# A macaron block on one core: attention's residual of batch 0, the order of the values and the fourth tile's low part

## The diff under test

Batch 0's old rows are no longer put into PSUM by identity matmuls. The first output matmul into each of its two banks opens the bank (`start=True`), and VectorE adds the old rows in units 16 and 17 (`add_attention`), where ScalarE copied the sums. The values of tile 0 are placed between the second and the third turn, those of tile 1 ahead of the first key projection. The weighted sum of tile 3 comes after the first turn. The low part of the fourth tile is made by VectorE straight from PSUM, and ScalarE writes only its high part. The six matmuls of the values of tile 3 are cut in two, three ahead of the first scores and three behind. On ScalarE and GpSimd the first tile's copies and split come ahead of the splits of the key's and the query's weights.

```diff
@@ -654,9 +654,10 @@
                 nc.gpsimd.tensor_tensor(wv_lo[:, u, :], wv_all[:, u, :], wv_hi[:, u, :].bitcast(f32), ALU.subtract).then_inc(wv_split, 1)
+            split_rows(pool, 0)
             split_lo(pool, ("k", 0))
             split_lo(pool, ("q", 0))
-            for i in range(SB):
+            for i in range(1, SB - 1):
                 split_rows(pool, i)
@@ -769,7 +770,8 @@
             rows = xT.rearrange("p (k t) -> p k t", k=KD)
-            ins = nc.scalar.activation(xnT[:, :, i * P:(i + 1) * P], rows, ACT.Copy)
+            if s != 1 or i != SB - 1:
+                ins = nc.scalar.activation(xnT[:, :, i * P:(i + 1) * P], rows, ACT.Copy)
             if s == 1:
@@ -785,15 +787,15 @@
             root(act_e, 1, 1)
+            turned(0)
+            root(act_e, 1, 2)
             split_hi(act_e, ("k", 0))
             split_hi(act_e, ("q", 0))
-            root(act_e, 1, 2)
-            turned(0)
             turned(1)
             root(act_e, 1, 3)
-            split_hi(act_e, ("q", 1))
             turned(2)
             turned(3)
+            split_hi(act_e, ("q", 1))
 
@@ -887,7 +889,7 @@
 
-            act_e.wait_ge(wo_mm, H if i < SB else UNITS)
+            act_e.wait_ge(wo_mm, UNITS)
             nc.scalar.activation(x_sb[:, i, :], res_ps[i], ACT.Copy).then_inc(x2_copied, 1)
@@ -924,9 +926,6 @@
                 nc.scalar.activation(oT_hi[n % 2], o_ps[:, :], ACT.Copy).then_inc(o_copied, 1)
-                if n in (OUT_AT, OUT_AT + 1):
-                    for i in range(2):
-                        residual_out(act_e, 2 * (n - OUT_AT) + i)
             more_second = moe_act(act_e, 1)
@@ -948,6 +947,11 @@
                     ins.then_inc(x_done, 1)
+
+        def add_attention(dve, i):
+
+            dve.wait_ge(wo_mm, H)
+            nc.vector.tensor_tensor(x_sb[:, i, :], res_ps[i], x_sb[:, i, :], ALU.add).then_inc(x2_copied, 1)
 
@@ -1329,6 +1333,11 @@
             normalise(dve, 1, SB - 1)
+            i = SB - 1
+            dve.wait_ge(xnT_copied, TT + SB)
+            dve.wait_ge(xnT_split, SB - 1)
+            nc.vector.tensor_tensor(xnT_lo[0][:, :, i * P:SB * P], xT_ps[(TT + i) % 2].rearrange("p (k t) -> p k t", k=KD),
+                                    xnT_hi[0][:, :, i * P:SB * P].bitcast(f32), ALU.subtract).then_inc(xnT_split, 1)
 
@@ -1383,6 +1392,9 @@
                     rotate(p)
+                if n in (OUT_AT, OUT_AT + 1):
+                    for i in range(2):
+                        add_attention(dve, 2 * (n - OUT_AT) + i)
                 for j in tiles_at(n, LATE_NORM_AT):
@@ -1808,7 +1820,8 @@
                     for o, w in ((oT_hi, hi), (oT_lo, hi), (oT_hi, lo)):
-                        ins = nc.tensor.matmul(res_ps[(n // H) * SB + t], o[n % 2][:, cols], w, start=False, stop=False,
+                        opens = n == 0 and t % 2 == 0 and o is oT_hi and w is hi
+                        ins = nc.tensor.matmul(res_ps[(n // H) * SB + t], o[n % 2][:, cols], w, start=opens, stop=False,
                                                skip_group_check=True)
@@ -1818,42 +1831,46 @@
 
-            def values(t):
-
-                pe.wait_ge(wv_split, KD)
-                pe.wait_ge(xnT_split, t + 1)
-                if t >= 2:
-                    pe.wait_ge(values_copied, t - 1)
+            def values(t, halves=range(KD)):
+
+                if halves[0] == 0:
+                    pe.wait_ge(wv_split, KD)
+                    pe.wait_ge(xnT_split, t + 1)
+                    if t >= 2:
+                        pe.wait_ge(values_copied, t - 1)
                 rows = slice(t * P, (t + 1) * P)
-                for k in range(KD):
+                for k in halves:
                     for w, x in ((wv_hi, xnT_hi), (wv_lo, xnT_hi), (wv_hi, xnT_lo)):
...
                                                start=(k == 0 and w is wv_hi and x is xnT_hi), stop=(k == KD - 1 and x is xnT_lo))
-                ins.then_inc(values_mm, 1)
+                if halves[-1] == KD - 1:
+                    ins.then_inc(values_mm, 1)
 
...
             keep_busy(22, bank[4])
-            for i in range(SB):
+            for i in range(SB - 1):
                 add_weighted(pe, 0, i)
             turn(pe, 1, 0)
-            residual(0)
+            add_weighted(pe, 0, SB - 1)
             turn(pe, 1, 1)
-            residual(1)
+            pe.wait_ge(x_done, SB - 1)
+            values(0)
             turn(pe, 1, 2)
             turn(pe, 1, 3)
-            values(0)
+            values(1)
             for p in (("k", 0), ("q", 0)):
                 project(p)
-            values(1)
             values(2)
...
                     project(p)
+                if n == 0:
+                    values(3, [0])
                 scores(n)
                 if n == 0:
-                    values(3)
+                    values(3, [1])
                 states(n)
...
                     output(n - 1)
```

## What the kernel has to compute

```python
def reference(x, ...):                    # x: 2 x 512 x 256, float32
    x = x + 0.5 * moe(layernorm(x))       # 32 experts, top 4, two sizes of expert
    x = x + attention(layernorm(x))
    x = x + 0.5 * moe(layernorm(x))
    return x

def attention(x):                         # 16 heads, 4 key heads, head size 128
    q, k, v = x @ wq.T, x @ wk.T, x @ wv.T
    q, k = rope(q), rope(k)
    o = lightning_attn(q, k, v)           # linear attention with decay, by chunks
    return o @ wo.T
```

## Baseline

| | before |
|---|---|
| time, median of 3 runs | 534.7 us (532.22 to 536.48) |
| profiled execution: time / span | 534.42 / 532.5 us |
| PE (TensorE matmul) busy | 512.7 us, 96% of the span |
| DVE (VectorE) busy | 325.0 us, 61% |
| POOL (GpSimd) busy | 283.1 us, 53% |
| ACT (ScalarE) busy | 174.1 us, 33% |
| mean granted TensorE clock | 0.987 of full speed |
| chain that ended last, by engine | PE 81%, DMA 6%, DVE 5%, issue 3%, POOL 3%, ACT 1% |

### One profiled run, no edit

The page is one execution under the profiler, slowest core; times in us unless marked ns, Lnnn a source line. Parts: engine busy times, 40 slices in busy tenths (PEclk is TensorE's granted clock), DMA queues, the critical chain, the costliest instruction groups (busy, mean ns, idle before and its releaser), DMA issues.

```text
span 532.5 us, 10865 instructions
## 1 busy us (share of the span) xinstructions
PE 512.7 (96%) x3668; PEld 439.4 (83%) x3668; DVE 325.0 (61%) x924; ACT 174.1 (33%) x495; POOL 283.1 (53%) x301
## 2 busy tenths in 40 slices
PE   8978999999999999999999999999989999999986
PEld 7867888887776899999999999999967778776665
DVE  5863444444446889998575877779857534433342
ACT  3201222222234444444433443434344322222220
POOL 0025666665434767667665664657454477665320
PEclk9779999999999999999999999999999999999999
DMA  7979999787473223222133121312368285786357
GB/s 211 341 191 327 330 342 322 226 303 254 139 275 125 83 78 109 63 68 79 54 91 105 55 86 61 100 50 60 107 184 317 61 318 166 250 293 219 120 176 265
DMA packets 55517, 93.24 MB, mean 175 GB/s; under 512 B 7456, under 2 KB 38176, under 8 KB 55456
## 3 DMA queue, kind: packets, MB, share of 16 engines
q1 hardware_dynamic: 46240, 71.49, 41.5%
q0 software_dynamic: 6912, 18.88, 10.8%
q10 hardware_dynamic: 2304, 2.10, 1.2%
HBM read 79.86 MB, written 12.58 MB: 174 GB/s over the span
## 4 chain that ended last, share of the span: by engine, by line
PE 81%; DMA 6%; DVE 5%; issue 3%; POOL 3%; ACT 1%; SPq 1%; POOLq 0%; DVEq 0%
PE bank L1630 12%; PE bank L1757 10%; PE bank L1625 9%; PE bank L1811 8%; PE bank L1651 6%; PE bank L1649 6%; PE bank L1793 5%; PE bank L1768 5%; PE bank L1799 4%; PE bank L1779 3%; PE bank L1577 3%; PE bank L1457 2%; DMA v_all<-z_dram 2%; DMA decay_all<-xn_dram,ids 2%; PE bank L1639 2%
## 5 line engine op out<-in xcount | busy, mean ns | idle before, releaser
L599 POOL DMA_INDIRECT decay_all<-xn_dram,ids x72 | 69.7, 969 | 86.3 <-PE bank L1577 37.3
L610 POOL DMA_INDIRECT z_dram<-probs_all,dest x72 | 70.3, 977 | 46.8 <-ACT probs_all L842 32.3
L676 POOL TENSOR_TENSOR shared<-shared 128x512 f32<-128x512 f32 x39 | 50.4, 1292 | 40.0 <-DVE shared L1347 39.8
L1630 PE MATMUL bank<-w_ch_sb,oT_all 128*128 128x256 f32 x256 | 67.8, 387 | 0.0
L1757 PE MATMUL bank<-split_sb 128*128 128x512 f32 x240 | 64.4, 404 | 0.3 <-POOL split_sb L648 0.3
L834 ACT ACTIVATE rot<-bank 128x224 f32<-128x224 f32 x72 | 25.7, 358 | 113.6 <-PE bank L1630 113.6
L1625 PE MATMUL bank<-w_exp_sb,oT_all 128*128 128x192 f32 (+1 forms) x336 | 53.2, 330 | 2.9 <-ACT oT_all L804 1.8
L1811 PE MATMUL bank<-split_sb 128*128 128x256 f32 x384 | 53.8, 289 | 0.0
L1630 PEld LDWEIGHTS bank<-w_ch_sb,oT_all 128*128 128x128 f32 x256 | 45.8, 190 | 8.9 <-issue 5.6
L1236 DVE TENSOR_TENSOR rot<-rot,bank 128x96 f32<-128x96 f32 x72 | 17.8, 247 | 55.3 <-ACT rot L834 55.2
L1757 PEld LDWEIGHTS bank<-split_sb 128*128 128x128 f32 x240 | 42.4, 189 | 7.8 <-issue 0.7
(11 more groups left out here) (233 smaller groups left out, 1028.2 us busy)
## 6 DMA issues: line engine op xcount, KB each, us to landing
shared<-w_up_piece SPq DMA_DIRECT2D x32, 448.0 KB, 5.5
w_exp_sb<-w_exp SPq DMA_DIRECT2D x32, 384.0 KB, 5.6
shared<-w_down_piece SPq DMA_DIRECT2D x32, 256.0 KB, 4.4
w_ch_sb<-w_ch SPq DMA_DIRECT2D x16, 384.0 KB, 5.6
shared<-z_dram SPq DMA_DIRECT2D x8, 512.0 KB, 5.3
wq_all<-wq SPq DMA_DIRECT2D x32, 128.0 KB, 2.0
decay_all<-decay SPq DMA_DIRECT2D x32, 128.0 KB, 2.2
wo_all<-wo SPq DMA_DIRECT2D x32, 128.0 KB, 2.1
```

Of the source, the lines that this page charges most:

```text
L599: pool.indirect_dma_start(out=xg[s], out_offset=None, in_=rows, in_offset=bass.IndirectOffsetOnAxis(ap=ids[late(t)][:, SEQ[l][t]:SEQ[l][t] ...
L610: pool.indirect_dma_start(out=z_dram[l][:, :], out_offset=bass.IndirectOffsetOnAxis(ap=dest[late(t)][:, SEQ[l][t]:SEQ[l][t] + 1], axis=0), ...
L676: nc.gpsimd.tensor_tensor(dst, rope_a[r % 2], rope_b[r % 2], ALU.add).then_inc(roped, 1)
L1630: ins = nc.tensor.matmul(h2[rows, :, MI:WI], xgT[s][:, k, rows], up_c[:, k * 2 * CI:(k + 1) * 2 * CI].rearrange("p (a n) -> p a n", a=2), ...
```

## Timing with the edit

New time over old: 0.9951, so close to no change.

The changed kernel took 532.06 us (median of 12 executions, 531.13 to 533.9) beside 534.68 us for the kernel before (12 executions): a ratio of 0.9951, 95% interval 0.9934 to 0.9967, which is 2.6 us less (1.8 to 3.5). The forecast was 533.3 us, 1.4 us less.

The account below looks back on a forecast made before the run. The kernel waits in turn for GpSimd's low part of the fourth tile, then TensorE's run through values 3. State products near 175.1 instead of 176.51, later units shifting equally: 534.7 - 1.4 = 533.3 us; range 530.9 to 535.6.

Parts of the forecast that it names:

- the values of one tile, out of the way: TensorE behind the first projections: values 1 leave this stretch, half of 2.72 us, a gain of 1.36 us.
- half of another tile's would fill 0.7 us of the wait for the first query: TensorE ahead of the first scores: half of values 3, 0.7 us, fills the wait for VectorE's first query.
- the first unit's scores: TensorE behind the first query: first scores start near 171.3 us and values 3 end near 172.8.
- the mask and the carried state, behind VectorE's rotation of the second query: Ahead of the first state products: these two release them near 175.1 us instead of 176.51, 1.4 us earlier.
- the key projection would start about when it did: First key projection: VectorE's subtraction, 0.45 us against GpSimd's 0.74, about cancels the third tile's delay of a few tenths.
- the identity matmuls lay in idle time: Batch 0's identity matmuls on TensorE: they lay in idle time, so they give little; no size stated.
- the four additions cost nothing on VectorE: VectorE's four additions, some 0.5 us each, fall in units where it waits 3.44 us.
- the units behind shift by as much: Units behind the first state products: they shift by the same 1.4 us.
- The strongest way to the other side: Values 0 delay third turn and key projection 1.5 us more; additions delay two units 0.5 us each: 536 us.

## Review

### Why the prediction was right in its sum, and which of its steps missed

The changed kernel took 532.06 us against 534.68 us (1.8 to 3.5 us less); the forecast was 1.4 us less, 533.3 us, in a range of 530.9 to 535.6. From the weighted sum that opens the changed stretch to the end of that stretch the traces show 1.44 us less. That this meets the forecast so closely is partly luck, for two of its terms missed by 0.3 us in opposite directions.

The main cause. Between the first turned tile of batch 0 and the first key projection, TensorE waits for the normalised tiles. That wait was partly filled with two identity matmuls that only put old rows into PSUM. The change takes them out and does the values of two tiles there instead of one, so that one more tile's values no longer stand behind the projections; half of another tile's now fill the wait for the first query. From the third weighted sum to the first state products the kernel takes 18.72 us instead of 20.16, 1.44 us less, and this repeats to 0.02 us in a second trace of each kernel: 1.12 us behind the start of the key projection and 0.32 us ahead of it. Neither half gave this alone: with the values moved but the identity matmuls kept among the turns the stretch was 20.50 us, and with the identity matmuls taken out but the values at their old places it was 21.07. The latter holds a fall of TensorE's clock. Without the fall that stretch would be 19.8 to 20.2 us, by an estimate: 0.89 us less for its first twelve projection matmuls (3.87 us there, 2.98 at full clock), and up to 0.4 us less ahead of them, where six matmuls of the values took 2.30 us instead of 1.63.

Point by point:

- That the values of one tile, out of the way, would give 1.36 us and that half of another tile's would fill 0.7 us of the wait for the first query: right in kind, too large by 0.3 us. From the key projection's start to the state products it fell by 1.12 us (12.00 to 10.88). With the values put back and the clock held at full speed this part was 11.97 us again, so the order of the values accounts for it. The half tile of values fills the wait (0.70 us in the chain, and the scores follow at once). The term that missed is the first unit's scores: their eight matmuls take 1.16 us in the chain instead of 0.89, and no other piece of this part differs by over 0.03 us, apart from the values taken out. Why they take longer was not tried.
- That the mask and the carried state, behind VectorE's rotation of the second query, release the first state products: this path missed, without harm to the sum. VectorE has done the mask at 172.57 us and then idles 0.69 us for ScalarE's copy of the state, which ends at 173.24 although the matmuls it waits for end at 172.42. ScalarE first copies the last tile's values and splits two pieces of weights, in the kernel before too; from the end of these values' matmuls to the state products both kernels take 2.28 us. The copy of the state put ahead of the two splits was not tried.
- That the key projection would start about when it did, since a gain from the subtraction on VectorE would be lost again to the first tile's values, which hold up the third turn: mis-sized by 0.3 us. It starts 7.84 us after the third weighted sum instead of 8.16. VectorE's subtraction was near its estimate (0.42 us against 0.45) and is worth 0.21 us, for with the low part on GpSimd again the start was at 8.05. The first tile's values did not hold up the third turn at all: it came 5.24 us after the weighted sum (160.57 - 155.33) against 5.35 before. This miss and that of the scores, 0.3 us each way, hide each other in the forecast.
- That the identity matmuls lay in idle time and their removal gives little: this step failed. It holds for the old order of work, where TensorE had nothing else to do there: the third turn came 5.35 us after the weighted sum with them, and 5.22 with neither them nor any values there. In the new order the first tile's values want the same time, and with the identity matmuls put back at their old places the stretch grew by 1.78 us (20.50 - 18.72), more than the whole gain. So at these places they exclude it, and their removal is a condition of the gain.
- That the four additions cost nothing on VectorE: right. Two take 0.75 us, VectorE still idles 2.78 us before its next split of the output (3.44 before), and four units of attention from there on take 29.0 us with the additions on VectorE and with the copies on ScalarE.
- That the units behind shift by as much: right. From the state products to the end of the span it is 355.99 and 356.18 us in the two traces before, 356.25 and 356.15 us after.
- The strongest way to the other side, a third turn held up by 1.5 us and two units delayed by 0.5 us each, adds up to 535.8 us, a little above the end of the range; neither happened.

What is left of the first comparison, 2.6 - 1.44 = 1.2 us by its middle and 0.3 us at least by its interval, is not explained by the stretch. The first pair of traces has 1.02 us of it ahead of the changed code, where expert results land at 155.33 instead of 156.35 us. But a second trace of the changed kernel has 156.94 us there, and one of the kernel before 155.68, and a second comparison, with the changed kernel run again, gives 1.8 us less (0.6 to 2.9). So the 1.44 us are shown; that a few tenths more are owed to the change, ahead of it, is neither shown nor excluded.

### What to carry to other kernels

Idle time is a place: work that costs nothing there today is in the way of the next thing that could be put there, so price a removal together with the move it makes room for. When the landing of a transfer moves a stage by a microsecond from one execution to the next, measure the changed stretch from the event that opens it to one behind it, and compare these lengths, not absolute times. Check what the moved work did for its old neighbours too: with matmuls of little use and the values both gone from a gap, TensorE's clock fell in the execution that was traced.

### What the runs showed of the hardware

With both the identity matmuls and the values gone from between the turns, TensorE was busy for 3.07 of 5 us, and in the 5 us after that the granted clock was 0.66 on average and 0.50 in windows of 1 us from 165 to 167 us, which is 1.2 GHz instead of 2.4; twelve 128x512 matmuls took 3.87 us instead of 2.98. In the changed kernel's second trace, where the weighted sum starts at nearly the same time (156.94 us beside 157.20), TensorE was busy for 4.18 of the same 5 us and the clock stayed at 1.00. Matmuls on a constant tile in the gap held it at 1.00 too, but, at 2.62 us, they were too long for the gap, and the key projection started 8.82 us after the weighted sum instead of 8.21. Each of these is one traced execution.

The Trainium skill, on its page "TensorE: Matmul & The Clock Gate", Part 1, says that the throttled clock is the default and that activity lifts it. The fall to 0.50 after the gap and the 1.00 with matmuls in it agree with that.

The third weighted sum starts when expert results land, and this varied from 154.4 to 157.2 us over eight executions of kernels whose work is the same up to there. A write of expert results at the end of the second expert stage took 2.54 us in the chain of one execution and 3.61 in that of another.
